# Latent attention entered batch by batch, and its stacked queries and keys fetched by six transfers per quad

## The chip, the cores and the metric

The kernel runs on one core of a Trainium2 chip, in one launch. The metric is the device time of the launch in microseconds (us). TensorE (PE) multiplies matrices and transposes, VectorE (DVE) and ScalarE (ACT) read its results, GpSimd (POOL) works on SBUF only, and SyncE (SP) issues the DMA transfers. The engines run apart and wait for each other by semaphores.

## The reference

Four pairs of layers act on x, which is 4 batches of 512 tokens of 128 numbers. Each pair is a cross attention to a context of 77 tokens and a feed-forward layer of its own kind. What this change touches is the end of the third cross attention and the beginning of the third feed-forward layer, which is a block of latent attention and experts:

```python
x = x + jnp.tanh(g_xattn[2]) * _L2_xattn_ref(_layernorm(x, axis=-1), ctx_1024, ctx_1024, ...)
x = x + jnp.tanh(g_ffn[2]) * _L2_ffn_ref(_layernorm(x, axis=-1), ...)

def _rmsnorm(x, g):
    return x * jax.lax.rsqrt(jnp.mean(x * x, axis=-1, keepdims=True) + EPS) * g

def _mla(h, Wq, Wdkv, Wuk, Wuv, Wo):          # 16 heads of 8, 64 latents
    q = (h @ Wq).reshape(B, S, HEADS, hd)
    c = h @ Wdkv
    k = (c @ Wuk).reshape(B, S, HEADS, hd)
    v = (c @ Wuv).reshape(B, S, HEADS, hd)
    scores = jnp.einsum('bqhd,bkhd->bhqk', q, k) / jnp.sqrt(jnp.asarray(hd, h.dtype))
    scores = jnp.where(causal, scores, -1000000000.0)
    ...
x = x + _mla(_rmsnorm(x, g1), Wq, Wdkv, Wuk, Wuv, Wo)      # x here is the layer norm y
```

So x is normalized twice on the way in: y is its layer norm, and y's root-mean-square norm goes into the attention.

## The kernel before

The stages run one after the other: X0, F0, X1, F1, X2 (third cross attention), MLA (latent attention), MOE, X3, F3. In a cross attention the 16 tiles of 128 tokens go through a skewed loop over all engines, and POOL's part of it is one multiplication of the probabilities per tile (`normalize`, L1784).

**The way into MLA.** During the last tiles of X2, DVE takes mean and variance of batches 0 to 2 (`early_moments`); batch 3 follows after the last tile (`moments_of_x`). POOL's `root` (L1758) raises variance plus epsilon to the power -1/2. POOL waits for the end of X2 (`starts(pool, MLA)`), then makes the four roots `rstd`. DVE waits for all four, makes the mean square of y for all 16 tiles from `rstd` and the variance (`msq`, L2542 to L2546), normalizes all 16 tiles of x into y (`normed`, L2023), and then y into `xn`, batch by batch (L2021), with the second roots `rrms` that POOL has made meanwhile. After the second roots POOL calls `fill(0)` (L1875, L1876): it clears slot 0 of the stacked queries and copies the heads' signs into slot 0 of the stacked keys, once the small weights (`ld["moe"]`) have landed. TensorE's `prepare(MLA, latents)` waits for the end of X2, runs `keep_warm(18)`, 144 matmuls without a use (L607), and then for each batch transposes `xn` (`turn`, L619), which ACT copies into FT (L1283), and multiplies by the latent weights (L1075); for batch 0 it makes the queries (L1078) and keys (L1080) too. A turn waits for a count of finished normalizations, `s_xn`.

**The stacks.** Queries and keys are fp32 and are split into three bf16 pieces each: the first piece, the rest's first piece, and so on (`split` on POOL, L1889 to L1895, the queries' four operations first, then the keys'). SP writes the pieces of a batch to DRAM (`spill`, L559, 384 KB, once for queries and once for keys) and fetches them again in another order (`stack`, L570). A quad is four heads of a batch; there are 16 quads. In a quad's slot the 72 rows of `keys` and `queries` hold all nine pairs of pieces, so that one matmul over 72 rows gives the fp32 product: row 8(3i + j) + d of `queries` (in U) holds piece j of dimension d, and of `keys` (in W) piece i. A fetch moves 8 rows of 4 KB (four heads of 512 numbers in bf16), 32 KB; there are nine for the queries and nine for the keys, in this order, each on SP's queue. There are four slots (`HOLD`). The fetch of quad n waits for its slot: for the first four quads until POOL's `fill` has prepared it, later until TensorE has done the last product of quad n - 4 (`kq_ps`). The fetch of the first quad waits for the spills too.

**The loop of MLA.** TensorE's `score` (L1136) runs eight steps ahead of `score_by_key` (L1148), a quad is four steps, and the first score of a quad waits until its 18 fetches have landed (`stacked`, L1134). DVE takes the largest of each row (L2567), ACT the exponents (L1673), POOL masks the diagonal; side jobs (`beside`) make the next batch's keys, queries and values in between.

## Time and profile before

| what | us |
|---|---|
| median of 3 runs | 1068.26 (1067.52 to 1071.05) |
| the profiled execution | 1069.67 |
| its span, first to last instruction | 1067.8 |
| last x of X2 written by DVE | 556.45 |
| first score of MLA on TensorE | 593.36 |

The profile is of one execution; times in it are counted from the span's start. TensorE is busy for 87% of the span, DVE 74, ACT 52, POOL 46. The span is best read stage by stage; in the stretch between X2 and MLA, from 556 to 593 us, most engines wait for one. A row of a timeline has start, duration, engine, line, operation, output and inputs with their shapes and a count; what stands in brackets is the idle time before it and what ended that. The granted clock is TensorE's, 1.0 for 2.4 GHz and 0.5 for 1.2 GHz.

### The profile page before, as it was taken

The numbers are of one execution on the slowest core, as the hardware profiler recorded it, in microseconds if no ns is written. First come the engines' busy times: TensorE is split into PE (matmuls) and PEld (weight loads), VectorE is DVE, ScalarE is ACT, GpSimd is POOL, SyncE is SP. The second block draws the span as 40 slices with busy tenths as digits, with TensorE's granted clock in tenths as the row PEclk, the third lists the DMA queues.
The fourth block names the chain that finished last, engine by engine and source line by source line (L and its number), as shares of the span: only waits on it lengthen the run. The fifth ranks groups of instructions, "written<-read, shape, count | busy, mean of one in ns | idle before, by whom it ended". The sixth has DMA issues, their size and how long they took to land.

```text
span 1067.8 us, 19863 instructions
## 1 busy us (share of the span) xinstructions
PE 930.5 (87%) x6481; PEld 664.1 (62%) x6481; DVE 787.7 (74%) x2077; ACT 557.5 (52%) x1493; POOL 488.5 (46%) x451
## 2 busy tenths in 40 slices
PE   6899985888788999789985698999989999989987
PEld 4787533777588999457773243434347677667773
DVE  6889998999767877599984576777734644589962
ACT  4665557886444556534432176666754233455523
POOL 6445553555076763536556667565521500034420
PEclk9999896999789999889998578999999999999989
DMA  9300000000111111300000312221011000000001
GB/s 323 145 1 1 2 5 1 1 1 1 40 45 39 47 46 58 129 1 0 0 1 34 100 61 75 65 78 46 23 50 51 1 1 2 1 1 1 1 1 39
DMA packets 29828, 40.55 MB, mean 38 GB/s; under 512 B 11468, under 2 KB 25036, under 8 KB 29228
## 3 DMA queue, kind: packets, MB, share of 16 engines
q1 hardware_dynamic: 27244, 34.28, 10.0%
q0 software_dynamic: 2496, 5.16, 1.8%
q8 instruction: 48, 0.79, 0.3%
q14 instruction: 40, 0.33, 0.1%
HBM read 31.44 MB, written 7.82 MB: 37 GB/s over the span
## 4 chain that ended last, share of the span: by engine, by line
PE 50%; issue 18%; DVE 14%; POOL 11%; ACT 3%; DMA 2%; SPq 1%; DVEq 0%; POOLq 0%; ACTq 0%
PE ps L901 7%; PE ps L794 7%; POOL att L1784 6%; PE ps L1164 4%; PE ps L830 4%; PE ps L820 4%; PE ps L1136 4%; PE ps L1148 3%; PE ps L767 3%; PE ps L913 3%; PE ps L746 2%; DVE x L2470 2%; DVE stats L1995 2%; DVE rs L2118 1%; POOL rstd L1758 1%
## 5 line engine op out<-in xcount | busy, mean ns | idle before, releaser
L1784 POOL TENSOR_TENSOR att<-att,ri 128x1232 f32<-128x1232 f32 x64 | 169.2, 2643 | 205.3 <-DVE ri L2124 205.3
L794 PE MATMUL ps<-VW,PT 128*128 128x128 f32 (+3 forms) x1280 | 157.6, 278 | 17.5 <-DVE x L2139 15.8
L794 PEld LDWEIGHTS ps<-VW,PT 128*128 128x128 f32 (+1 forms) x1280 | 148.4, 192 | 35.2 <-DVE x L2139 28.3
L1367 ACT ACTIVATE PT<-ps 128x512 f32<-128x512 f32 x128 | 70.5, 594 | 89.7 <-PE ps L767 89.0
L767 PE MATMUL ps<-W,att 128*128 128x128 f32 (+1 forms) x640 | 86.5, 281 | 16.2 <-POOL att L1784 14.7
L1758 POOL TENSOR_TENSOR rstd<-ve,minus_half 128x4 f32<-128x4 f32 x38 | 38.8, 1037 | 117.6 <-DVE ve L2010 96.6
L830 PEld LDWEIGHTS ps<-U,att 128*128 128x128 f32 x512 | 67.3, 194 | 33.7 <-issue 29.6
L767 PEld LDWEIGHTS ps<-W,att 128*128 128x128 f32 (+1 forms) x640 | 72.4, 143 | 22.6 <-POOL att L1784 15.8
L2567 DVE CUSTOM_DVE_ANT_0 C<-ps,cmaskb 128x512 bf16<-128x512 f32 (+1 forms) x128 | 71.1, 555 | 20.4 <-PE ps L1136 17.6
L2567 DVE CUSTOM_DVE_ANT_0 U<-ps,cmaskb 128x384 bf16<-128x384 f32 (+1 forms) x128 | 53.9, 421 | 43.4 <-PE ps L1136 43.4
L901 PE MATMUL ps<-PT,att 128*128 128x128 f32 x624 | 80.9, 285 | 4.2 <-issue 2.8
L2118 DVE TENSOR_REDUCE rs<-att 128x16 f32<-128x1232 f32 (+1 forms) x64 | 83.6, 1306 | 1.0 <-ACT att L1353 0.8
L1136 PE MATMUL ps<-W,U 72*128 72x512 bf16 (+3 forms) x256 | 68.5, 345 | 16.3 <-DMA W<-split 9.4
L901 PEld LDWEIGHTS ps<-PT,att 128*128 128x128 f32 x624 | 76.0, 199 | 7.5 <-issue 4.7
L2271 DVE SCALAR_TENSOR_TENSOR U<-ps,w_all,U 128x128 f32<-128x128 f32 x128 | 36.0, 344 | 59.0 <-PE ps L830 58.8
L1415 ACT ACTIVATE att<-ps 128x512 f32<-128x512 f32 x64 | 38.1, 597 | 76.6 <-PE ps L820 76.5
L1148 PE MATMUL ps<-U,W 108*128 108x512 bf16 (+3 forms) x256 | 73.4, 327 | 4.9 <-ACT VW L1673 2.1
L1359 ACT ACTIVATE att<-att 128x1232 f32<-128x1232 f32 x48 | 59.2, 1233 | 34.9 <-DVE att L2110 34.9
L830 PE MATMUL ps<-U,att 128*128 128x128 f32 x512 | 68.5, 279 | 3.1 <-DVE U L2271 2.4
L820 PE MATMUL ps<-FT,U 128*128 128x512 f32 x128 | 65.9, 602 | 0.0
L1841 POOL DMA_INDIRECT PT<-normed,VBD x39 | 42.2, 1083 | 39.7 <-DVE VBD L2374 28.1
L1441 ACT ACTIVATE FT<-ps,att 128x128 f32<-128x128 f32 x156 | 44.5, 367 | 27.0 <-PE ps L901 26.9
(429 smaller groups left out, 2129.8 us busy)
## 6 DMA issues: line engine op xcount, KB each, us to landing
U<-in_ffn SPq DMA_DIRECT2D x1, 6176.0 KB, 23.3
U<-split SPq DMA_DIRECT2D x144, 32.0 KB
W<-split SPq DMA_DIRECT2D x144, 32.0 KB
W<-in_packed SPq DMA_DIRECT2D x1, 2162.5 KB, 23.3
U<-in_ffn SPq DMA_DIRECT2D x1, 2060.0 KB, 9.7
U<-in_moe SPq DMA_DIRECT2D x1, 2048.0 KB, 7.4
split<-VBD SPq DMA_DIRECT2D x4, 384.0 KB, 2.9
split<-W SPq DMA_DIRECT2D x4, 384.0 KB, 2.7
```

Source lines behind the costliest of these rows:

```text
L767: q = pe.transpose(ps[0:m, (3 if s == X2 else 4) + k, (c % 4) * P:(c % 4 + 1) * P], att[:, 2 + t.slot(2), c * P:c * P + m], ident)
L794: q = mm(attended(s, t), PT[0:m, t.slot(2), c, :], batch(VW, t.group)[0:m, c * D:(c + 1) * D], start=(c == 0), stop=(c == NC - 1))
L820: mm(ps[:, u % 2, :], W1M[:, e, j * P:(j + 1) * P], FT[:, cols(c)], start=True, stop=True)\
L830: t = mm(ps[:, 4 + e % 2, i * D:(i + 1) * D], hh[:, u % 2, i * P:(i + 1) * P], W2M[:, e, j, :], start=(j == 0 and i == 0), stop=(j == J2 - ...
L901: t = mm(ps[:, 2 + 2 * k + a, c * P:(c + 1) * P], chosen1[:, k, at:at + P], pickedT[:, k, :], start=True, stop=True)
L1136: mm(ps[:, 2 * (t % RINGS), 0:(i + 1) * P], queries[0:STACK, n % HOLD, g, i * P:(i + 1) * P], keys[0:STACK, n % HOLD, g, 0:(i + 1) * P], s ...
L1148: mm(ps[:, 2 * (t % RINGS) + 1, 0:S - j * P], keys[0:rows, n % HOLD, g, j * P:(j + 1) * P], queries[0:rows, n % HOLD, g, j * P:S], start=T ...
L1359: go(att[:, 2 + t.slot(2), :], att[:, t.slot(2), :], ACT.Exp, scale=scale).then_inc(expd, 1)
L1367: go(PT[:, t.slot(2), 4 * k:4 * k + 4, :].rearrange("p c n -> p (c n)"), ps[:, k0 + k, :], ACT.Copy).then_inc(probsT, 1)
L1784: tt(p, p, over_keys(ri[:, t.slot(2), :]), ALU.mult).then_inc(probs, 1)
L2118: v.tensor_reduce(rs[:, t.slot(2), 0:n], heads(att[:, 2 + t.slot(2), :])[:, 0:n, :], AX.X, ALU.add)\
L2567: v.tensor_tensor_reduce(unused[t % 2][:, 0:z], ps[:, 2 * (t % RINGS), 0:z], visible[:, S - z:S], -1.0, -NEG, ALU.add, ALU.min, nm[:, n % ...
```

## The change

First, the way into MLA goes by batch. POOL makes the roots of batches 0 to 2 ahead of its wait for the end of X2, and `fill(0)` already ahead of X2's loop, behind the first scores of X2 and the load of the weights. DVE makes the mean squares of batches 0 to 2 and, after batch 0's y, those of batch 3; then it takes turns: y of batch b + 1, `xn` of batch b. The counts that `turn` and DVE wait for follow that order, and a later count of the semaphore `scratch` is moved on by two. Second, `keep_warm` at MLA runs 8 turns (64 matmuls) instead of 18. Third, `stack` fetches three pieces at once: for each i one transfer of 24 rows of 4 KB, 96 KB, so three for the queries and three for the keys. On the side of DRAM the queries' transfer has three blocks of 8 rows, one per piece; the keys' transfer reads the same block of 8 rows three times (`to_broadcast`).

```diff
--- before.py
+++ after.py
@@ -78,7 +78,7 @@
 SHARES = [(h, r, min(KEYS, r + P - (h * KEYS + r) % P)) for h in range(H)
           for r in (0, P - h * KEYS % P) if r < KEYS]
 
-WARM = {MLA: 18, F3: 10}
+WARM = {MLA: 8, F3: 10}
 FOLDS = 3 * H
 BY_DVE = FOLDS // 3
 EARLY = 3
@@ -564,11 +564,15 @@
                 b, c = divmod(n, 4)
                 sp.wait_ge((k_spilled, q_spilled)[side], 16 * (b + 1))
                 for i in range(PIECES):
-                    for j in range(PIECES):
-                        at = HD * (PIECES * i + j)
-                        src = split2[side, b, (i, j)[side], 32 * c:32 * c + 32, :].rearrange("(d g) n -> d g n", g=WAYS)
-                        sp.dma_start((keys, queries)[side][at:at + HD, n % HOLD, :, :], src)\
-                            .then_inc(stacked[n % HOLD], 16)
+                    at = HD * PIECES * i
+                    to = (keys, queries)[side][at:at + HD * PIECES, n % HOLD, :, :]
+                    rows = slice(32 * c, 32 * c + 32)
+                    if side == 1:
+                        src = split2[side, b, :, rows, :].rearrange("j (d g) n -> j d g n", g=WAYS)
+                    else:
+                        src = split2[side, b, i:i + 1, rows, :].rearrange("j (d g) n -> j d g n", g=WAYS)\
+                            .to_broadcast([PIECES, HD, WAYS, S])
+                    sp.dma_start(to, src).then_inc(stacked[n % HOLD], 16)
 
             spill(1, 0)
             spill(0, 0)
@@ -622,7 +626,6 @@
             def prepare(s, after):
 
                 starts(pe, s)
-                first = B if s == MLA else 0
                 ahead = 1 if turn_bank(s, 1) != 7 else 0
                 if s in WARM:
                     pe.wait_ge(turned_sb, TURN0[s] + 1)
@@ -632,7 +635,7 @@
                         if b == 0 and ahead:
 
                             pe.wait_ge(turned_sb, TURN0[s] + 1)
-                        turn(TURN0[s] + b, ROUND0[s] + first + b + 1, s=s, b=b)
+                        turn(TURN0[s] + b, ROUND0[s] + (min(2 * b + 3, B + b + 1) if s == MLA else b + 1), s=s, b=b)
                     if after is not None and b >= ahead:
                         after(b - ahead)
 
@@ -1131,7 +1134,7 @@
                 n, g = divmod(step, WAYS)
                 t, i = WAYS * step + way, TB - 1 - way
                 if g == 0 and way == 0:
-                    pe.wait_ge(stacked[n % HOLD], 16 * 2 * PIECES * PIECES * (n // HOLD + 1))
+                    pe.wait_ge(stacked[n % HOLD], 16 * 2 * PIECES * (n // HOLD + 1))
                 wait(pe, qk_max, t - RINGS + 1)
                 mm(ps[:, 2 * (t % RINGS), 0:(i + 1) * P], queries[0:STACK, n % HOLD, g, i * P:(i + 1) * P],
                    keys[0:STACK, n % HOLD, g, 0:(i + 1) * P], start=True, stop=True).then_inc(qk_ps, 1)
@@ -1862,12 +1865,6 @@
             for b in range(B):
                 add_routed(b)
             roots(X2)
-            cross(X2)
-            starts(pool, MLA)
-            roots(MLA)
-            for b in range(B):
-                root(ROUND0[MLA] + B + b, b, msq, rrms)
-            pool.wait_ge(ld["moe"], 32)
 
             def fill(r):
 
@@ -1875,7 +1872,16 @@
                 pool.memset(queries[:, r, :, :], 0.0).then_inc(rows_zero, 1)
                 pool.tensor_copy(keys[:, r, :, :], chosen_row.unsqueeze(2).to_broadcast([P, WAYS, S]))\
                     .then_inc(rows_zero, 1)
+            pool.wait_ge(ld["moe"], 32)
+            pool.wait_ge(scores, tiles_before(X2) + 3)
             fill(0)
+            cross(X2)
+            for b in range(B - 1):
+                root(ROUND0[MLA] + b, b)
+            starts(pool, MLA)
+            root(ROUND0[MLA] + B - 1, B - 1)
+            for b in range(B):
+                root(ROUND0[MLA] + B + b, b, msq, rrms)
 
             def split(side, b, ops):
 
@@ -2538,16 +2544,24 @@
             n0 = ROUND0[MLA]
             moments_of_x(MLA, EARLY)
 
-            dve.wait_ge(s_rstd, n0 + B)
-            tt(msq[:, :], rstd[:, :], rstd[:, :], ALU.mult).then_inc(scratch, 1)
-            dve.wait_ge(scratch, 1)
-            tt(msq[:, :], msq[:, :], mv[:, :, 1], ALU.mult).then_inc(scratch, 1)
-            dve.wait_ge(scratch, 2)
-            ts(msq[:, :], msq[:, :], RMS_EPS, None, ALU.add).then_inc(s_ve, B)
+            def mean_squares(at, k, rounds):
+                dve.wait_ge(s_rstd, n0 + k)
+                tt(msq[:, at], rstd[:, at], rstd[:, at], ALU.mult).then_inc(scratch, 1)
+                dve.wait_ge(scratch, 2 * rounds - 1)
+                tt(msq[:, at], msq[:, at], mv[:, at, 1], ALU.mult).then_inc(scratch, 1)
+                dve.wait_ge(scratch, 2 * rounds)
+
+            mean_squares(slice(0, 3 * TB), B - 1, 1)
+            ts(msq[:, 0:3 * TB], msq[:, 0:3 * TB], RMS_EPS, None, ALU.add).then_inc(s_ve, B - 1)
+            normed(n0, None, rows_of(x, 0), rows_of(y, 0), 0)
+            mean_squares(slice(3 * TB, NT), B, 2)
+            ts(msq[:, 3 * TB:NT], msq[:, 3 * TB:NT], RMS_EPS, None, ALU.add).then_inc(s_ve, 1)
             for b in range(B):
-                normed(n0 + b, None, rows_of(x, b), rows_of(y, b), b)
-            dve.wait_ge(s_xn, TB * (n0 + B))
-            norm_y(MLA, n0 + B, rrms)
+                if b + 1 < B:
+                    normed(n0 + b + 1, None, rows_of(x, b + 1), rows_of(y, b + 1), b + 1)
+                nth = TURN0[MLA] + b
+                dve.wait_ge(s_xn, TB * (n0 + min(2 * b + 2, B + b)))
+                normed(n0 + B + b, nth, rows_of(y, b), xn_of(nth), b, rms=rrms)
 
 
             v.memset(visible[:, 0:S - P], 0.0).then_inc(mask_set, 1)
@@ -2584,7 +2598,7 @@
                     tt(yb, yb, ps[:, 7, :].rearrange("p (i d) -> p i d", d=D), ALU.add)\
                         .then_inc(x_new, 1)
                     dve.wait_ge(x_new, XNEW0[MLA] + n + 1)
-                    moments(ROUND0[MOE] + n, rows_of(y, n), n, rms=n + 3)
+                    moments(ROUND0[MOE] + n, rows_of(y, n), n, rms=n + 5)
                 elif name == "route":
                     dve.wait_ge(extra_ps, put(name, n))
                     v.tensor_copy(GM[:, 0, n * TB:(n + 1) * TB, :],
```

DVE's order, from the moments of the last batch on (`msq` holds the mean squares, U is y, PT and xn_s are the two buffers of `xn`), before:

```order
L2010 TENSOR_SCALAR ve<-mv 128x4
L2542 TENSOR_TENSOR msq<-rstd 128x16
L2544 TENSOR_TENSOR msq<-msq,mv 128x16
L2546 TENSOR_SCALAR msq<-msq 128x16
L2023 TENSOR_SCALAR U<-x,mv,rstd 128x128 x16
L2021 TENSOR_SCALAR PT<-U,rrms 128x128 x4
L2021 TENSOR_SCALAR xn_s<-U,rrms 128x128 x4
```

And now:

```order
L2016 TENSOR_SCALAR ve<-mv 128x4
L2549 TENSOR_TENSOR msq<-rstd 128x12
L2551 TENSOR_TENSOR msq<-msq,mv 128x12
L2555 TENSOR_SCALAR msq<-msq 128x12
L2029 TENSOR_SCALAR U<-x,mv,rstd 128x128 x4
L2549 TENSOR_TENSOR msq<-rstd 128x4
L2551 TENSOR_TENSOR msq<-msq,mv 128x4
L2558 TENSOR_SCALAR msq<-msq 128x4
L2029 TENSOR_SCALAR U<-x,mv,rstd 128x128 x4
L2027 TENSOR_SCALAR PT<-U,rrms 128x128 x4
L2029 TENSOR_SCALAR U<-x,mv,rstd 128x128 x4
L2027 TENSOR_SCALAR xn_s<-U,rrms 128x128 x4
```

Ahead of batch 0's `xn` (the first PT) stand now eight normalizations of x and six small operations, where sixteen and three stood.

POOL's order around the loop of X2 (its multiplications left out; `x_new` is the wait for the end of X2, `var_eps` for variances, U and W hold the slots), before:

```order
...
L1758 TENSOR_TENSOR rstd<-ve,minus_half 128x4 [waits var_eps,x_new]
L1758 TENSOR_TENSOR rstd<-ve,minus_half 128x4 [waits var_eps] x3
L1758 TENSOR_TENSOR rrms<-msq,minus_half 128x4 [waits var_eps] x4
L1875 MEMSET U 128x2048 [waits loaded_moe]
L1876 CAST W<-U 128x2048
L1889 CAST VBD<-W 128x512 [waits q_flat]
```

And now:

```order
L1872 MEMSET U 128x2048 [waits scores,loaded_moe]
L1873 CAST W<-U 128x2048
...
L1761 TENSOR_TENSOR rstd<-ve,minus_half 128x4 [waits var_eps] x3
L1761 TENSOR_TENSOR rstd<-ve,minus_half 128x4 [waits var_eps,x_new]
L1761 TENSOR_TENSOR rrms<-msq,minus_half 128x4 [waits var_eps] x4
L1895 CAST VBD<-W 128x512 [waits q_flat]
```

The memset and the cast stand ahead of the loop now, three roots ahead of the wait for `x_new`, and the split of the queries right behind the second roots.

SP's order at the first quad, before:

```order
L559 DMA split<-VBD 128x3x512 [waits q_split]
L559 DMA split<-W 128x3x512 [waits k_split]
L570 DMA U<-split 8x2048 [waits q_spilled,rows_zero]
L570 DMA U<-split 8x2048 x8
L570 DMA W<-split 8x2048 [waits k_spilled]
L570 DMA W<-split 8x2048 x8
```

And now:

```order
L559 DMA split<-VBD 128x3x512 [waits q_split]
L559 DMA split<-W 128x3x512 [waits k_split]
L575 DMA U<-split 24x1x2048 [waits q_spilled,rows_zero]
L575 DMA U<-split 24x1x2048 x2
L575 DMA W<-split 24x1x2048 [waits k_spilled]
L575 DMA W<-split 24x1x2048 x2
```

The waits stand where they stood; behind each there are three transfers of 24 rows instead of nine of 8.

## Rows read from the trace of the kernel before

**Rows 1.** Timeline of DVE (start us, us, operation [idle before]), X2 and MLA

```profile
...
456.16 1.44 DVE L2110 TENSOR_TENSOR att<-att,mx 128x1232 f32<-128x1232 f32 x1
...
560.84 0.17 DVE L2542 TENSOR_TENSOR msq<-rstd 128x16 f32<-128x16 f32 x1 [2.52 <-POOL rstd L1758]
...
561.42 4.18 DVE L2023 TENSOR_SCALAR U<-x,mv,rstd 128x128 f32<-128x128 f32 x16
565.64 4.05 DVE L2021 TENSOR_SCALAR PT<-U,rrms 128x128 f32<-128x128 f32 x4
569.61 0.86 DVE L2021 TENSOR_SCALAR xn_s<-U,rrms 128x128 f32<-128x128 f32 x4
...
```

**Rows 2.** Timeline of POOL in the same two stretches

```profile
...
461.92 3.35 POOL L1784 TENSOR_TENSOR att<-att,ri 128x1232 f32<-128x1232 f32 x1 [20.37 <-DVE ri L2124]
...
556.87 3.94 POOL L1758 TENSOR_TENSOR rstd<-ve,minus_half 128x4 f32<-128x4 f32 x4 [4.49 <-DVE x L2139]
...
565.73 1.80 POOL L1875 MEMSET U<- 128x2048 bf16 x1
567.48 1.93 POOL L1876 CAST W<-U 128x2048 bf16<-128x2048 f32 x1
...
```

**Rows 3.** Timeline of TensorE's matmuls, way into MLA

```profile
...
556.99 8.20 PE L607 MATMUL ps<-identb 128*128 128x128 bf16 x144 [0.59 <-issue]
569.75 1.11 PE L619 MATMUL ps<-W,PT 128*128 128x128 f32 x4 [4.56 <-DVE PT L2021]
571.72 1.97 PE L1075 MATMUL ps<-FT,W 128*64 128x512 f32 x2 [0.86 <-ACT FT L1283]
573.62 2.08 PE L1078 MATMUL ps<-FT,U 128*128 128x512 f32 x2
...
576.98 1.07 PE L1075 MATMUL ps<-FT,W 128*64 128x512 f32 x2 [0.78 <-ACT FT L1283]
577.98 1.12 PE L1080 MATMUL ps<-C,U 64*128 64x512 f32 x2
579.03 0.66 PE L619 MATMUL ps<-W,PT 128*128 128x128 f32 x4
...
593.36 1.12 PE L1136 MATMUL ps<-W,U 72*128 72x512 bf16 x3 [9.38 <-DMA W<-split]
...
```

**Rows 4.** Two stretches: busy times by engine, granted clock (PEclk), DMA share, GB/s

```profile
...
565.20:569.70 4.50, 0.00 (x0) 0.00 (x0) 4.46 (x7) 0.00 (x0) 4.21 (x3) 0.91 0.00 0
569.70:572.00 2.30, 1.40 (x5) 1.00 (x6) 1.65 (x8) 0.69 (x1) 0.00 (x0) 0.50 0.00 0
...
```

**Rows 5.** Timeline of SP's queue: DMA issues of latent attention

```profile
...
584.35 0.38 SPq L559 DMA_DIRECT2D split<-W  x1
584.85 3.69 SPq L570 DMA_DIRECT2D U<-split  x9
...
622.42 2.99 SPq L570 DMA_DIRECT2D U<-split  x9
...
632.16 2.98 SPq L570 DMA_DIRECT2D U<-split  x9
...
748.05 2.97 SPq L570 DMA_DIRECT2D U<-split  x9
...
```

**Rows 6.** Chain of waits: the last fetch before the first score

```profile
...
591.31 1.91 DMA W<-split
...
```

**Rows 7.** The page's DMA issues: count, KB each, us to landing

```profile
...
U<-in_moe SPq DMA_DIRECT2D x1, 2048.0 KB, 7.4
...
split<-W SPq DMA_DIRECT2D x4, 384.0 KB, 2.7
```

**Rows 8.** DMA view, 126 to 150 us, the 25 copies of the values

```profile
...
DMA packets 5134, 0.18 MB, mean 8 GB/s; under 512 B 5132, under 2 KB 5132, under 8 KB 5132
...
```

**Rows 9.** DMA view, 796 to 800 us

```profile
...
U<-in_rope SPq DMA_DIRECT2D x1, 512.0 KB, 3.7
```

**Rows 10.** DMA view, 598 to 610 us: packets, MB, share of 16 engines

```profile
...
q1 hardware_dynamic: 558, 1.15, 32.2%
...
```

## Prediction

> **What bounds the kernel now.** I read the chain of waits first, between the last tiles of the third cross attention (X2) and the first score of latent attention (MLA). It never leaves one thread there: each engine has one piece of work, and the next waits for it. So a microsecond taken out between 556.4 and 593.4 us is a microsecond of the kernel, as long as the piece behind it does not wait for something else. From 558.32 us, where DVE has written the last batch's variance, DVE waits 2.52 us for POOL's four roots, does three small operations, 16 normalizations of x (4.18 us) and only then batch 0's four second normalizations, and these take 4.05 us where the next four take 0.86 [rows 1]. The 4.05 us are those in which POOL runs its memset and its cast, the call `fill(0)` [rows 2]. TensorE has ended its keep-warm loop at 565.19 us and waits until 569.75; the clock falls towards the end of that idle time (mean 0.91 of 2.4 GHz, then 0.50, the 1.2 GHz level), and the transposes, latents and queries on the path run at half speed [rows 3, 4]. From 584.35 us SP issues the second spill and then 18 fetches, and the last of them lands 1.9 us after its issue; the first score starts at 593.36 [rows 3, 5, 6].
>
> **Part one, the way in by batch: minus 7.0 us.** Before, from 558.32 us to the transposes: 2.52 + 0.58 + 4.18 + 4.05, in all 11.4 us [rows 1]. After: the wait for POOL goes, because the roots of batches 0 to 2 stand ahead of POOL's wait for X2's end, and POOL was idle for 4.49 us just there [rows 2]; a root takes 3.94 / 4 = 0.99 us. DVE then does three small operations (0.58), batch 0's four normalizations (4.18 / 4 = 1.05), three small operations again for the last batch (0.58), batch 1's four (1.05), and batch 0's second four at the free price of 0.86. That is 4.1 us; with 0.2 us for the waits between them, 4.3, so the first transposes start at about 562.7 us. POOL keeps up: the last batch's root ends at 558.32 + 0.99 = 559.3, the first of the second roots at 560.3, and DVE wants that at 561.6. Batches 2 and 3 follow while TensorE is busy with 0 and 1. The gain is 11.4 - 4.3 = 7.1; I take 7.0. From the copied queries on, POOL's two splits run as before, so everything up to the second spill moves with it. The fills 1 to 3, which stay behind the splits, still end before they are wanted.
>
> **Part two, the shorter keep-warm loop and the clock: minus 2.3 us.** 144 matmuls took 8.20 us, so 64 take 3.64 and end at about 560.6 [rows 3]. The idle time to 562.7 is then 2.1 us instead of 4.56. Before, the clock held for 0.82 x 4.5 = 3.7 us of its idle time (0.91 is 82% at 1.0 and the rest at 0.5) [rows 4], so I let it hold now. Then the transposes cost 0.66 instead of 1.11, the latents 1.07 instead of 1.97, the queries 1.12 instead of 2.08 us [rows 3], together 2.3. If it falls, this term is zero; these are the ends. The later fall, in TensorE's long wait for the stacks, stays.
>
> **Part three, fill(0) at the start of X2: plus 0.7 us.** It costs 1.80 + 1.93 us of POOL. There POOL is idle for 20.37 us until its first normalization at 461.92 [rows 2], so POOL itself has room; and the load that it waits for is issued before X2 and takes 7.4 us [rows 7]. But it starts with the first scores, at about 453.2, and ends at about 456.9, while DVE wants to start a tensor-tensor operation at 456.16 [rows 1]. The trace of before has no such pair. The nearest row is DVE's batch 0, which was held to the end of the fill [rows 1, 2]; so I hold the operation to the end of the cast, 0.7 us; the ends are 0 and the cast's 1.93. The Trainium skill says in "SBUF — State Buffer", section "SBUF: two separate sides", that DVE and GpSimd share one port pair as an exclusive lock, that a DVE operation with two SBUF inputs is kept out only by a GpSimd operation that reads SBUF, and that the loser blocks for the whole instruction. By that the memset is free and the cast costs the same 0.7; no row here shows this pair, and rows 1 agree for the other kind of operation.
>
> **Part four, six fetches per quad instead of eighteen.** The issues are cheap, 0.3 to 0.4 us each: 6.4 us for eighteen [rows 5, 6], 2.1 for six. The question is what a 96 KB fetch costs in the queues. The trace shows how many DMA engines a transfer gets. The 25 small copies of the values (77, 51, 26, 77, 25, 52, ... rows of four 32-byte pieces, 1232 rows in all) give 4928 data packets and, in 5132, 204 completions [rows 8]. 204 is the sum of the largest divisors up to 16 of the outermost sizes (77 gives 11, 51 gives 3, 53 gives 1; a single row counts by its four pieces). So a transfer of 8 rows gets 8 engines, one row each. In the change the outermost size is 24 on the side of SBUF and 3 on that of HBM (3 x 8 rows); 3 is the largest number that divides both. I therefore take three engines, always the same three, with eight 4 KB rows each; no row shows a transfer with unequal sides.
>
> The price of rows that queue: 512 KB on 16 engines is 8 rows of 4 KB per engine and lands 3.7 us after its issue; 2048 KB is 32 times 4 KB per engine and lands after 7.4 [rows 7, 9]. So one more 4 KB costs (7.4 - 3.7) / 24 = 0.154 us, and the fixed part is 2.5. A quad's six fetches put 48 rows on each of the three: 2.5 + 48 x 0.154 = 9.9 us from first issue to last landing, where now it is 6.4 + 1.9 = 8.3. At the start the spill goes ahead: 0.5 + 9.9 + 0.2 after the second spill's issue, 10.7 with the semaphore, against 593.36 - 584.35 = 9.0. **Plus 1.7 us.** Later each quad's fetch is covered by the time in which the matmuls work through another quad: the issues of successive quads lie 9.7 us apart in the first pair and 11.4 in the mean of eleven [rows 5]. 9.9 us is just over the first, and TensorE wants the first score some 0.5 us before the next issue; three or four close quads lose 0.5 us or a little more. **Plus 2.0 us** (0 to 4).
>
> The Trainium skill, "DMA: Bandwidth & Descriptors", section "Why a DMA increments its semaphore by 16 and not by 1", states the rule as: the largest number up to 16 that divides the slowest dimension of both access patterns, and on this kind of queue the lowest-numbered engines. It speaks against this change; the 204 completions agree, and for unequal sides no run here shows it.
>
> **Sum.** -7.0 - 2.3 + 0.7 + 1.7 + 2.0 = -4.9 us. The profiled execution took 1069.67 us (span 1067.8 and 1.9 around it), so it would take 1064.8; the median of the three runs, 1068.26, becomes 1063.4.
>
> **The rivals.**
> (a) The clock falls in the 2.1 us after the shorter loop. For it: TensorE's other waits lost the clock. Against it: it lasted 3.7 us in the same place. Part two is lost: 1063.4 + 2.3 = 1065.7.
> (b) A 96 KB fetch is spread over eight engines or more, by its 24 rows. For it: every 8-row transfer was. Against it: the divisors. Then the second half of the stack is issued when the spill has landed (2.7 us [rows 7]), takes 1.0 us to issue and 1.9 to land: 5.7 with the semaphore instead of 9.0, and no quad waits: -7.0 - 2.3 + 0.7 - 3.3 = -11.9, so 1056.4.
> (c) The other side: the three engines take longer per row, and every quad waits for its fetch. The rows of the stacks now take 0.322 x 16 x 12 us / 281 (1.15 MB of 4 KB) = 0.22 us each [rows 10], though they are single and not queued. At 0.22 a quad needs 2.5 + 48 x 0.22 = 13.1 us; the eleven later issues lie 125.6 us apart and would need about 144. That is 18 us, with 4.8 at the start and 1 in quads 1 to 3: -8.6 + 23.8 = +15, so 1083. It decides from about 0.185 us per row on; there start and quads together eat the 8.6 us of the other parts. For it speaks that the price of 0.154 comes from loads on 16 engines, against it that these ran in queues as the new ones will.
> (d) The change does not do what it says: DVE waits for a root or a batch in another place, and only the fill's 3.2 us come back. -3.2 + 0.7 + 1.7 + 2.0 = +1.2, with the clock lost: about 1069.
>
> **How the numbers follow.** Forecast 0.45, (a) 0.15, (b) 0.20, (c) 0.12, (d) 0.08. A measurement can tell about 0.3% (3.2 us) from no change. The forecast lies 4.9 us below, with ends of the unknown costs some 2 us on either side, so four fifths of it are faster; of (a) two fifths, of (b) all. Faster 0.64, same 0.24 (the rest of the forecast and of (a), half of (d), a little of (c)), slower 0.12. The range reaches from (b), 1055, to 1069; it leaves out most of (c).
>
> **What would show it.** Right: DVE's second four for batch 0 take 0.9 us and end at about 562.7 (less what X2 lost); granted clock 1.0 from there to the latents; 3 completions per stack fetch and about 8 us between the first and the last landing of a quad; the first score 10.7 us after the second spill's issue. Wrong: 8 or more completions per fetch (b), a clock of 0.5 at the first transposes (a), waits of TensorE's score line for the stacks in most quads (c).

## The result and the profile after

The changed kernel takes 1072.99 us (median of 16 runs, 1070.03 to 1078.62), the kernel before on the same chip 1069.73 (16 runs, 1064.48 to 1072.49). The ratio is 1.0035, with a 95% interval of 1.0019 to 1.005: slower by a third of a per cent, where 1063.4 us, faster by half a per cent, was forecast. The profiled execution of after took 1073.3 us (span 1071.3), 3.6 more than that of before, so the two traces can be set against each other piece by piece. Five points divide them, each a row of a timeline: the last x of X2, the first transposes of the way in, the second spill's issue, the first and the last score.

| stretch, us | before | after | difference |
|---|---|---|---|
| start to last x of X2 | 556.45 | 558.30 | +1.85 |
| last x to first transposes | 13.30 | 5.92 | -7.38 |
| first transposes to second spill | 14.60 | 13.37 | -1.23 |
| second spill to first score | 9.01 | 10.95 | +1.94 |
| first score to end of last score | 174.01 | 184.96 | +10.95 |
| last score to the end | 300.39 | 297.76 | -2.63 |

The last row is no effect of the change: over the kernels below it lies between 297.5 and 300.5 us without following any edit. Of the first row, 1.30 us stand already ahead of X2's first scores (454.51 against 453.21 us for DVE's first operation on them). Single executions of one kernel differ by as much, so the stretches are read for where the time went and the medians for how much it is. The change gains 8.6 us on the way in and loses 12.9 from the stacks on.

The way in, DVE of after, timeline (the columns are those of [rows 1]). At the start of X2, the tensor-tensor operation that took 1.44 us beside nothing takes 2.02; from the last x on, y and `xn` now take turns:

```profile
457.46 2.02 DVE L2116 TENSOR_TENSOR att<-att,mx 128x1232 f32<-128x1232 f32 x1
...
558.30 0.35 DVE L2145 SCALAR_TENSOR_TENSOR x<-ps,tg,x 128x128 f32<-128x128 f32 x1 [2.23 <-PE ps L797]
...
560.64 1.11 DVE L2029 TENSOR_SCALAR U<-x,mv,rstd 128x128 f32<-128x128 f32 x4
...
562.13 1.11 DVE L2029 TENSOR_SCALAR U<-x,mv,rstd 128x128 f32<-128x128 f32 x4
563.27 0.89 DVE L2027 TENSOR_SCALAR PT<-U,rrms 128x128 f32<-128x128 f32 x4
```

TensorE of after, the same stretch (compare [rows 3]):

```profile
558.84 3.73 PE L611 MATMUL ps<-identb 128*128 128x128 bf16 x64 [0.58 <-issue]
564.22 0.66 PE L623 MATMUL ps<-W,PT 128*128 128x128 f32 x4 [1.65 <-DVE PT L2027]
565.74 1.54 PE L1078 MATMUL ps<-FT,W 128*64 128x512 f32 x2 [0.86 <-ACT FT L1286]
567.21 2.08 PE L1081 MATMUL ps<-FT,U 128*128 128x512 f32 x2
569.07 0.87 PE L623 MATMUL ps<-W,xn_s 128*128 128x128 f32 x4
...
588.54 1.12 PE L1139 MATMUL ps<-W,U 72*128 72x512 bf16 x3 [10.82 <-DMA W<-split]
```

The transposes ran at full clock (0.66), and the clock fell within the first latents (1.54; 1.07 is their time at 2.4 GHz, 1.97 at 1.2). The last row is the first score, 10.8 us behind its stacks. SP's queue of after (compare [rows 5]):

```profile
577.59 0.38 SPq L559 DMA_DIRECT2D split<-W  x1
578.09 2.22 SPq L575 DMA_DIRECT2D U<-split  x3
580.36 2.53 SPq L575 DMA_DIRECT2D W<-split  x3
```

Three issues take 2.2 to 2.5 us where nine took 3.0 to 3.7. And TensorE's waits between 560 and 800 us, by line and by what was waited for (us in total, times, longest), after:

```profile
PE ps L1139 <- DMA W<-split: 18.6, 7, 10.8
PE ps L1139 <- DVE VBD L2581: 5.9, 13, 2.0
```

and before:

```profile
PE ps L1136 <- DMA W<-split: 9.4, 1, 9.4
PE ps L1136 <- DVE VBD L2567: 6.1, 13, 2.0
```

Before, the stacks are waited for once, at the start. After, six later quads wait as well, 18.6 - 10.8 = 7.8 us in all, 0.7 to 1.9 each. That isn't all of the 10.95. The busy times and granted clock (the column after POOL's) of five stretches and of the whole loop, after. The stretches begin within 0.4 us of the first score of quads 4, 5, 6, 12 and 15, counted from 0; that of quad 12 reaches 2 us into quad 13:

```profile
627.47:638.89 11.42, 9.97 (x77) 4.30 (x76) 7.46 (x36) 7.94 (x27) 6.28 (x13) 1.00 0.14 52
638.89:653.25 14.36, 13.95 (x78) 5.65 (x79) 7.24 (x33) 8.27 (x20) 9.87 (x13) 0.76 0.12 43
653.25:664.47 11.22, 8.23 (x68) 3.01 (x65) 7.72 (x36) 7.08 (x18) 8.24 (x16) 1.00 0.32 113
726.10:740.88 14.78, 13.70 (x102) 7.09 (x102) 8.82 (x38) 8.87 (x28) 5.66 (x10) 0.88 0.11 42
762.01:773.27 11.26, 11.03 (x78) 4.83 (x79) 6.88 (x31) 6.79 (x17) 4.70 (x6) 0.85 0.01 3
588.58:773.27 184.69, 165.61 (x1061) 70.58 (x1062) 124.69 (x552) 107.26 (x285) 103.25 (x163) 0.83 0.17 62
```

and the same stretches before:

```profile
631.34:641.46 10.12, 9.73 (x80) 4.31 (x76) 7.41 (x34) 7.64 (x26) 6.02 (x10) 1.00 0.20 59
641.46:653.58 12.12, 11.40 (x84) 4.80 (x81) 7.53 (x35) 8.47 (x22) 9.88 (x15) 1.00 0.17 51
653.58:666.08 12.50, 10.54 (x66) 3.65 (x63) 7.13 (x33) 6.55 (x17) 7.74 (x13) 0.73 0.34 110
723.70:736.94 13.24, 12.29 (x102) 6.08 (x99) 9.31 (x42) 8.82 (x29) 6.66 (x14) 1.00 0.17 52
756.54:767.15 10.61, 10.04 (x83) 4.69 (x80) 7.23 (x33) 7.57 (x19) 5.58 (x10) 1.00 0.01 3
593.40:767.15 173.75, 160.71 (x1062) 68.52 (x1062) 124.22 (x552) 105.95 (x285) 105.25 (x164) 0.85 0.22 65
```

Quads 5, 12 and 15 follow a wait for a stack (1.1, 1.9 and 1.4 us). Where the clock was 1.00 it is now 0.76, 0.88 and 0.85, and the same products keep TensorE busy longer. Quad 6 went the other way: it follows no wait, and the clock that fell in it before (0.73) now holds (1.00), which gives 2.3 us of busy time back. On balance TensorE is busy over the loop for 165.6 us instead of 160.7 (+4.9) and idle for 19.1 instead of 13.0 (+6.0): the waits themselves, and behind them slower quads.

The page's DMA issues of after show the spills (KB each, median us to landing; on the page of before these are 2.9 and 2.7, the second in [rows 7]):

```profile
split<-VBD SPq DMA_DIRECT2D x4, 384.0 KB, 5.3
split<-W SPq DMA_DIRECT2D x4, 384.0 KB, 7.2
```

### The profile page after: what moved, and what is told of

It is laid out like the page before. It is cut to its first block, busy times and chain, and to the rows that moved or that the text cites. A ratio compares the mean times of both kernels' runs of the same rounds, so it can differ in the third digit from the quotient of the medians.

```text
span 1071.3 us, 19495 instructions
## 1 busy us (share of the span) xinstructions
PE 928.9 (87%) x6401; PEld 663.5 (62%) x6401; DVE 787.3 (73%) x2080; ACT 559.0 (52%) x1493; POOL 488.1 (46%) x451
## 4 chain that ended last, share of the span: by engine, by line
PE 27%; issue 11%; POOL 5%; DMA 5%; DVE 5%; ACT 3%; SPq 2%; POOLq 0%; DVEq 0%; ACTq 0%
DMA W<-split 5%; POOL att L1787 4%; PE ps L833 4%; PE ps L823 4%; PE ps L1139 3%; PE ps L797 3%; PE ps L1167 3%; PE ps L1151 2%; SPq L575 2%; PE ps L770 1%; DVE rs L2124 1%; DVE mx L2107 1%; PE ps L749 1%; PE ps L1253 1%; PE ps L1260 1%
## 5 line engine op out<-in xcount | busy, mean ns | idle before, releaser
L1787 POOL TENSOR_TENSOR att<-att,ri 128x1232 f32<-128x1232 f32 x64 | 169.2, 2643 | 191.8 <-DVE ri L2130 191.8
L1139 PE MATMUL ps<-W,U 72*128 72x512 bf16 (+3 forms) x256 | 71.6, 356 | 25.5 <-DMA W<-split 18.6
L1139 PEld LDWEIGHTS ps<-W,U 72*128 72x128 bf16 x256 | 26.0, 107 | 62.8 <-DVE VBD L2581 29.9
```

The source lines that it names most:

```text
L1139: mm(ps[:, 2 * (t % RINGS), 0:(i + 1) * P], queries[0:STACK, n % HOLD, g, i * P:(i + 1) * P], keys[0:STACK, n % HOLD, g, 0:(i + 1) * P], s ...
L1787: tt(p, p, over_keys(ri[:, t.slot(2), :]), ALU.mult).then_inc(probs, 1)
```

## The experiments

The theory after the result (A): the loss is the large fetch. A fetch whose two sides have 24 and 3 as outermost counts is served by three DMA engines, on which its rows queue. Rival B: the fetches matter little, and the way in's gain is lost to the clock, to the early fill or to an earlier start that runs into a later wait. Rival C: three engines are not the point; a fetch of 96 KB, or its longer issue, is slow. Ten kernels ran; every time is a median, beside that of the kernel before on the same chip.

| kernel | this, us | before, us | ratio, 95% interval | to transposes | to 2nd spill | to 1st score | scores |
|---|---|---|---|---|---|---|---|
| changed kernel | 1072.99 | 1069.73 | 1.0035 (1.0019 to 1.005) | 5.92 | 13.37 | 10.95 | 184.96 |
| e1_eighteen | 1059.97 | 1069.13 | 0.9915 (0.9894 to 0.9936) | 5.93 | 12.92 | 9.21 | 174.91 |
| e2_six_alone | 1081.98 | 1069.13 | 1.0125 (1.0096 to 1.0154) | 13.30 | 14.59 | 11.00 | 186.21 |
| e3_rows_by_d | 1057.68 | 1069.13 | 0.9906 (0.9883 to 0.9928) | 5.93 | 13.12 | 7.40 | 172.85 |
| e4_eighteen_warm11 | 1059.75 | 1069.13 | 0.9906 (0.9886 to 0.9926) | 5.93 | 12.27 | 9.49 | 172.61 |
| e5_by_d_warm11 | 1057.42 | 1070.12 | 0.9881 (0.9862 to 0.99) | 5.93 | 12.27 | 7.55 | 170.74 |
| e6_fill_back | 1059.52 | 1070.12 | 0.9889 (0.9873 to 0.9906) | 5.92 | 15.38 | 8.76 | 173.95 |
| e7_twelve_three | 1088.17 | 1070.12 | 1.0157 (1.0135 to 1.018) | 5.93 | 12.26 | 12.57 | 197.71 |
| e8_twelve_four | 1073.19 | 1070.12 | 1.0026 (1.0009 to 1.0044) | 5.93 | 13.31 | 11.14 | 186.17 |
| e9_warm_at_stack | 1058.70 | 1068.30 | 0.9913 (0.989 to 0.9936) | 5.93 | 12.27 | 7.36 | 173.52 |

The last four columns are the stretches of the first table, from the last x of X2 on, read in each kernel's trace; that is one execution, which lies up to 4.2 us from the kernel's median.

### The two parts apart

**e1_eighteen**: the changed kernel with the old fetches.

```diff
-                    at = HD * PIECES * i
-                    ... one fetch of 24 rows
+                    for j in range(PIECES):
+                        at = HD * (PIECES * i + j)
+                        ... one fetch of 8 rows
```

> The changed kernel with the kernel before's eighteen fetches of 32 KB a quad put back; way in by batch, the early fill and 64 warming products stay. Theory A (the six large fetches lose the time, because each of them is served by three DMA engines and the later quads wait for them): the way in's gain is left over, 1061 to 1064 us, no later quad waits for its stack, the first score comes 9.0 us after the second spill's issue. Rival B (the gain of the way in is lost to the cold clock, to the fill in the second cross block or to the earlier start of the quads, and the fetches matter little): 1069 to 1073 us.

**e2_six_alone**: the kernel before with the diff of `stack` and of the count that `score` waits for, and nothing else.

> The kernel before with the six fetches of 96 KB a quad alone; the way in, the fill's place and the 144 warming products are those of before. Theory A: about +1.9 us at the first quad and +8 in the later ones, 1078 to 1081 us, with seven waits of TensorE for stacks. Rival B: the fetches cost only the start's +1.7 to +2, 1070 to 1073 us, and the later waits don't come, since the quads start as late as before.

e1 is 9.2 us faster than before, e2 12.9 us slower; together -9.2 + 12.9 = +3.7, and the change as a whole gave +3.3. The two parts add up. TensorE's waits for the stacks, e1 and e2:

```profile
PE ps L1135 <- DMA W<-split: 8.9, 1, 8.9
```

```profile
PE ps L1140 <- DMA W<-split: 20.2, 8, 11.4
```

With eighteen fetches the later quads never wait, though they start 6.9 us earlier than before; with six they wait, though they start later than before. So B falls: neither the earlier start nor the clock on the way in makes the quads wait. In e2 the first score comes 11.0 us after the second spill instead of 9.0, and the scores take 186.2 instead of 174.0 us. e1 was faster than theory A's range and e2 slower than either theory's, each by one microsecond; the expected +8 for the later quads still had no room for the clock.

### How many engines, at the same size

**e3_rows_by_d**: the same six fetches, with the rows in another order. Row 24 i + 3 d + j takes the place of 24 i + 8 j + d on both sides, so the product over the 72 rows is the same sum.

```diff
-  src = split2[side, b, :, rows, :].rearrange("j (d g) n -> j d g n", g=WAYS)
+  src = split2[side, b, :, rows, :].rearrange("j (d g) n -> d j g n", g=WAYS)
...
-      .to_broadcast([PIECES, HD, WAYS, S])
+      .to_broadcast([HD, PIECES, WAYS, S])
```

> The changed kernel, still with six fetches of 96 KB, but the 24 rows of a fetch ordered by channel first and piece second, for queries and keys alike, so that the outermost counts of its two sides are 24 and 8 in place of 24 and 3; what is computed is the same. Theory A (three engines serve a fetch because 3 is the outermost count): eight engines serve it, 8 completions a fetch, the first score comes 6 to 7 us after the second spill's issue, no later quad waits, 1057 to 1062 us. Rival C (the size of a fetch or the longer issue of 0.7 us each is what costs, not the number of engines): landings stay above 5 us, later quads wait, 1070 us or more.

e3 takes 11.5 us less than the kernel before, where the change takes 3.3 more; between the two only the order of the rows differs. The size is the same, the number of issues is the same, and an issue takes nearly the same (0.642 against 0.674 us in the median). What differs is the number of completions. The DMA view from 555 to 800 us counts small packets, the completions among them; after, then e3:

```profile
DMA packets 5815, 12.85 MB, mean 52 GB/s; under 512 B 416, under 2 KB 3488, under 8 KB 5792
```

```profile
DMA packets 6584, 15.51 MB, mean 63 GB/s; under 512 B 928, under 2 KB 4000, under 8 KB 6432
```

416 is 96 fetches x 3 + 128 for the eight spills on 16 engines; 928 is 96 x 8 + 128 + 32 for two more loads that fall into e3's window. The Trainium skill ("DMA: Bandwidth & Descriptors", section "Why a DMA increments its semaphore by 16 and not by 1") says the largest number up to 16 that divides the slowest dimension of both sides. It holds here for unequal sides, 24 and 3 as well as 24 and 8. In e3 the scores' waits for stacks are again one, the first:

```profile
PE ps L1139 <- DMA W<-split: 7.1, 1, 7.1
```

It was 7.4 us from the spill to the first score, a little over the 6 to 7 expected. In the packets of quad 4, the 144 rows of after run from 1.52 to 9.71 us after the first issue and those of e3 from 1.45 to 6.25, with a median of 0.159 us a row in both; 48 rows one behind the other are 7.6 us at that price and 8.3 at after's mean of 0.172 us, and from the first to the last it was 8.2. The packets show the engines in a second way: over quads 4 to 14, the mean number of rows under way at once was 2.8 to 3.0 in after and 5.1 to 7.4 in e3. That is A, with the number in it.

### Twelve fetches: where the theory was too short

**e7_twelve_three** and **e8_twelve_four** cut each fetch in two by channels. In e7 the piece is outermost (12 and 3), in e8 the channel (12 and 4).

```diff
+  for e in range(2):
+      at = HD * PIECES * i + HD * PIECES // 2 * e
+      rows = slice(32 * c + 16 * e, 32 * c + 16 * e + 16)
+      src = ... "j (d g) n -> j d g n"   # e8: "-> d j g n"
+      sp.dma_start(to, src).then_inc(stacked[n % HOLD], 16)
```

> The changed kernel with each of the six fetches cut in two (twelve of 48 KB a quad, 12 rows each, half of the channels), piece outermost as in the change, so that 3 still is the largest number that divides both outermost counts. Theory A (what counts is how many rows queue on one DMA engine): 4 rows on each of three engines twelve times are again 48 rows, the first score comes 10.5 to 11 us after the second spill's issue, the later quads wait 7 to 9 us in all, 1070 to 1074 us. Rival C (a fetch of 96 KB is slow because of its size): half of the extra time goes, 1064 to 1067 us.

> The same twelve fetches of 48 KB, with the channel outermost: 12 rows on the one side, 4 times 3 on the other, so that 4 divides both. Theory A: four engines with 36 rows each a quad; by the rows of the change (10.95 us at the start with 48 rows, 0.159 us a row) the first score comes about 9.0 us after the second spill's issue, and no later quad waits, 1058 to 1062 us. Rival C: as the kernel with twelve fetches and three engines.

Both expectations of A missed, by 14 and by 11 us, and C's were no better: halving the size made it no better in e8 and worse in e7. TensorE's waits for the stacks, e7 and e8:

```profile
PE ps L1140 <- DMA W<-split: 31.0, 10, 12.9
```

```profile
PE ps L1140 <- DMA W<-split: 17.8, 7, 10.9
```

The queue of SP shows a cost that was left out. A quad's fetches in e7, then in e8:

```profile
618.02 4.30 SPq L576 DMA_DIRECT2D U<-split  x6
622.37 4.26 SPq L576 DMA_DIRECT2D W<-split  x6
```

```profile
617.52 3.83 SPq L576 DMA_DIRECT2D U<-split  x6
621.39 3.80 SPq L576 DMA_DIRECT2D W<-split  x6
```

An issue of 12 rows takes 0.67 us in e7 and 0.60 in e8, hardly less than one of 24 rows, and twice the 0.295 us of the 8-row fetches of before. Twelve of them need 8.6 and 7.7 us, and the last rows end 11.5 and 9.8 us after the first issue. In after the last issue stands 3.6 us behind the first and the rows need 6.1 more: the engines' queues are late. In e8 it is the issues: the last stands 7.1 us behind the first, and the rows end 2.7 us later. In e7 the run doesn't tell the two apart: the last issue stands 7.9 us behind the first, but 2.7 to 2.8 rows are under way at once, nearly as many as in after, and a row takes 0.195 us in the mean. Neither expectation had a price for the issues. So a quad's stack is set by two chains, the issues and the fullest engine's rows. Estimates from the first row (1.5 us after the first issue, 1.4 in e8) and after's 0.172 us a row are 9.8 us for the rows and 10.1 for the issues in e7, 7.6 and 9.0 in e8. The longer of the two is below what was measured, 11.5 and 9.8, so it is a lower bound.

**e10_flat_source** measures what an issue depends on.

```diff
-  src = ... "j (d g) n -> d j g n"   # queries; keys: the same with to_broadcast
+  src = split2[side, b, i, 0:HD * PIECES * WAYS, :].rearrange("(d g) n -> d g n", g=WAYS)
```

> A measurement of the issue alone. As the kernel with rows by channel and 88 warming products, but each of the six fetches reads 24 rows of 4 KB that lie one behind the other in HBM, the first 24 of its piece, whichever the quad: the scores are computed from the wrong rows, only sizes and counts stay. So both sides have 24 as the outermost count and the source has two levels in place of three. In the runs so far an issue of 8 rows with a source of two levels took 0.295 us, one of 12 or 24 rows with a source of three levels 0.60 to 0.68. Theory L (the levels of the source set the issue): about 0.3 us an issue. Rival N (the number of rows or completions sets it): 0.6 us or more. If the rule of the largest common divisor up to 16 holds, there are 12 completions a fetch (1152 for the stacks).

SP's issues of a quad in e10, as against 2.0 us for three in e3:

```profile
614.22 1.13 SPq L570 DMA_DIRECT2D U<-split  x3
615.40 1.18 SPq L570 DMA_DIRECT2D W<-split  x3
```

0.36 us in the median with 24 rows and a source of two levels, 0.64 with 24 rows and three levels, 0.30 with 8 rows and two levels. The levels are most of it, the rows little; in e10 the source of a fetch is also one unbroken block, and that this adds nothing isn't shown. The small packets are 1312 = 96 x 12 + 160, so 24 and 24 gave 12 engines. Its time, 1058.88 us in a single run, is no faster than e5: the start, 7.3 us, is by then no matter of issues.

### The clock on the way in

**e4_eighteen_warm11** is e1 with `WARM = {MLA: 11}`, 88 products; **e5_by_d_warm11** is e3 with the same.

> As the first of these four (eighteen fetches, way in by batch), with 88 warming products in place of 64, so that TensorE is busy until the first transposes of the way in. If the clock falls between the warming's end and the latents because the warming is too short, the latent and query products of the first batch run at 1.0 to 1.1 us in place of 1.5 to 2.1, and the spills and with them the end come 1.5 to 2 us earlier than in that kernel: 1060 to 1062 us. If it falls all the same, nothing changes: within 1 us of it.

> The changed kernel with the fetches' rows ordered by channel first (eight engines) and 88 warming products in place of 64: the two edits that the first four runs point to. The order alone gave 1057.7 us, with the second spill issued 13.1 us after the first transposes; with 88 products it was 12.3 there. So 0.8 us less, 1056 to 1058 us, which times can't tell from the order alone; the trace should show latents and queries of the first batch at 1.07 and 1.12 us and the second spill 12.3 us after the first transposes. Rival: the wait for the stacks takes the gain back, and the first score comes as late after the transposes as without the edit (20.5 us).

In the times neither can be told from its partner. In the traces the effect is plain: from the first transposes to the second spill it is 12.26 to 13.37 us in the five kernels with 64 products (after, e1, e3, e7, e8) and 12.27 in the four with 88 and the early fill (e4, e5, e9, e10). With 64 the clock falls somewhere in the first latents, the queries or the second transposes, or, in e7, not at all; with 88 there is 0.3 us of idle time ahead of the transposes, and it holds until the latents are done. The first latents and the queries of e4:

```profile
565.25 1.07 PE L1074 MATMUL ps<-FT,W 128*64 128x512 f32 x2 [0.86 <-ACT FT L1282]
566.25 1.13 PE L1077 MATMUL ps<-FT,U 128*128 128x512 f32 x2
```

The gain was 0.65 us in e4, less than the 1.5 to 2 expected, because e1 had lost only the queries and the second transposes; of that 0.28 went into the later stacks. e5 has both edits, took 1057.42 us, and has the lowest ratio to before of all, 0.9881, though its interval overlaps those of e1, e3, e4, e6 and e9.

### The fill

**e6_fill_back** is e5 with `fill(0)` behind the second roots, where it was before.

```diff
-            pool.wait_ge(ld["moe"], 32)
-            pool.wait_ge(scores, tiles_before(X2) + 3)
-            fill(0)
             cross(X2)
...
                 root(ROUND0[MLA] + B + b, b, msq, rrms)
+            pool.wait_ge(ld["moe"], 32)
+            fill(0)
```

> As the one before, with the fill of the first stack's place put back behind the second roots, where the kernel before has it. If POOL's fill holds DVE (as the 4.05 us of four normalizations in place of 0.86 before the change say), the operation in the second cross block that took 2.02 us takes 1.44 again, and the second normalizations of the second batch, which now lie beside the fill, are held for some 3 us; the keys and the second spill come 1 to 2 us later, 1056.5 to 1059 us. If the 4.05 us had another cause, the second spill comes no later and only the 0.58 us are gained.

The operation in X2 takes 1.44 us again. On the way in, DVE's timeline of e6, with POOL's fill at 564.27 to 567.95 us:

```profile
563.11 1.11 DVE L2028 TENSOR_SCALAR U<-x,mv,rstd 128x128 f32<-128x128 f32 x4
564.25 4.35 DVE L2026 TENSOR_SCALAR xn_s<-U,rrms 128x128 f32<-128x128 f32 x4
568.52 3.35 DVE L2028 TENSOR_SCALAR U<-x,mv,rstd 128x128 f32<-128x128 f32 x4
```

Four normalizations take 4.35 us instead of 0.87, as they did beside the fill before [rows 1, 2], and the next four 3.35 beside POOL's split. TensorE waits for them, the clock falls, and the second spill comes 3.1 us later than in e5. That is more than the 1 to 2 us expected, since the expectation left the clock out. It shows that POOL's fill holds DVE. What its place ahead of X2 is worth is less sure: these traces give 2.5 us up to the second spill (3.1 less the 0.6 in X2), and the medians differ by 2.1, from four runs each that overlap (1055.59 to 1059.68 us in e5, 1058.08 to 1063.76 in e6).

### What a wait does to the clock

**e9_warm_at_stack** is e5 with `keep_warm(13)` behind `prepare(MLA, latents)`.

> The best kernel so far (rows by channel, 88 warming products) with 104 more warming products between the last latents and the first score, where TensorE waits 7.9 us for the first stacks. It asks what such a wait costs besides its own length. In every kernel so far the granted clock of the first three quads is 0.50 to 0.65. Theory W (the idle wait ahead of a quad is what lowers its clock): the first three quads run at 1.0, their products take half, and they become bound by VectorE's 6.5 to 7.5 us a quad, so the first four quads take 31 to 34 us in place of 37.7 and the whole 1050 to 1055 us. Rival V (the clock is low there because the first quads leave TensorE idle in short pieces anyway): 0.50 to 0.65 stays, 1056 to 1058 us.

Windows of e9: the products without a use, the rest of the wait, the first quad.

```profile
577.50:583.40 5.90, 5.90 (x105) 5.76 (x104) 0.00 (x0) 0.59 (x1) 5.84 (x5) 1.00 0.43 137
583.40:586.00 2.60, 0.68 (x4) 0.22 (x3) 0.23 (x1) 0.00 (x0) 2.60 (x2) 1.00 0.42 137
585.07:594.00 8.93, 6.69 (x24) 3.24 (x24) 6.54 (x29) 1.05 (x8) 6.24 (x10) 0.71 0.44 141
```

The first scores ran at full clock (0.65 us for three instead of 1.12), and the clock fell all the same within the first quad, in which TensorE waits for DVE between the scores. The quad took 8.93 us, as in e5 (8.91), and the first four together 37.9 (37.7 in e5), so V's forecast came and W's didn't; the time, 1058.70 us, is 0.7 above V's range and no faster than e5. That the loop's own short waits are the reason fits the rows, but no run varied them.

It doesn't contradict the quads above. There the loop was full: ahead of fourteen of the seventeen waits counted next, the quad before ran at 1.00. Read from the first score of a quad to that of the next, the twelve traces hold seventeen waits of 1.1 to 3.5 us for the stack of a later quad, all in after, e2, e7 and e8, and the quad behind ran at 0.56 to 0.88 every time. The shorter waits there, up to 0.9 us, left it at 1.00. In the eight kernels in which no later quad waits, the same quads (4, 5, 7, 8, 11, 12 and 15) are at 1.00 throughout, e3 among them, which differs from after only in the order of the rows. From the first to the last score TensorE is busy for 156.2 to 161.1 us in those eight and for 165.0 to 169.2 us in the four with waits. Quads 6, 9, 10 and 13 can fall below 1.00 without any wait for a stack, and why is not known.

## Why the prediction was wrong

**Part one, -7.0: right.** Last x to transposes went from 13.30 to 5.92 us, -7.4. The roots, the mean squares and the free price of 0.86 (0.89 measured) came as worked out, and e1 gives parts one to three together as 9.2 us in the median, where they add up to 8.6.

**Part two, -2.3: half.** The change gave 1.2; rival (a) is half true. The transposes did run at 0.66 us, as forecast. The step that failed is that the idle time was counted to the transposes only. Behind them TensorE waits another 0.86 us for ACT's copy, and from the latents on the clock fell, in four of the five kernels with 64 products. In e7 the same work and the same waits kept it (1.07 us for the latents, 1.12 for the queries), so with 64 products it is not certain either way. With 88 the 2.3 us come in full (14.60 - 12.27).

**Part three, +0.7: right** (+0.6: 2.02 against 1.44 us).

**Part four, the engines: right.** Three completions a fetch, 0.159 us a row in the median (0.172 in the mean) where 0.154 was derived, and 8.2 us from a quad's first row to its last where about 8 were forecast. The start cost 1.94 us, forecast 1.7. The issues were mis-sized: not 0.3 to 0.4 us but 0.67. In the change it didn't show, since the rows' queue ends later; in e8 it decided, and in e7 it may have.

**Part four, the later quads, +2.0 (0 to 4): the step that failed.** They cost 10.95. The fetch was sized nearly right: the quads that wait start 10.2 to 11.1 us after their first issue, where 9.9 and 0.2 were forecast. Two things were wrong with what it was compared to. First, three or four close quads at 0.5 us or a little more was a guess beside a mean of 11.4 us; six quads waited, 1.3 us on average, because the short ones are a good deal shorter than the mean. From the quads' lengths in before nearly half of the waiting could have been seen: counted between first scores, quads 4, 7 and 14 last 10.1, 9.4 and 9.3 us, and the stack of the next is issued 0.6 us after such a quad's start, so that 10.2 us for the fetch are 0.7, 1.4 and 1.5 us too long. Behind these three, after waited 1.1, 0.7 and 1.4 us. The last of the three did not stand among the distances between issues at all, since no issue follows quad 15's. Quad 12's stack had 10.0 us before and waited 1.9; those of quads 7 and 11 had 12.4 and 10.9, and their waits (1.8 and 0.8) could not be read from before. Second, the sum held the waits alone. TensorE's clock falls behind the longer ones, and over the loop the same products took 4.9 us more. Such a term was in no rival for the loop, though [rows 3, 4] showed what a wait does to the clock on the way in.

**The rivals.** (c) named the right place and the right sign and gave 1083, by a dearer row and a wait in every quad, where six waited. Its break-even point (0.185 us a row; its own terms give some 0.195) was wrong, because it rested on the same comparison: at 0.159 the loop already ate the gain. (b) was not what the change does, but it priced what it could do: 1056.4 forecast for eight engines, 1057.68 measured in e3. That it came so near is in part luck: it put 3.3 us on an earlier first score, with 1.0 us for three issues where e3's took 2.4, and e3 gained 1.6 there. (d) did not come: DVE's operations ran in the order drawn, without a wait up to batch 0's `xn`. The chances contain a slip: four fifths of 0.45, two fifths of 0.15 and 0.20 make 0.62 for faster, not 0.64.

**What stays open.** Why an issue with three levels costs twice as much, and why 0.60 with four engines and 0.67 with three, was not taken further. Nor were the clock's falls in quads without a wait, and the 3 us by which the end of the program differs from run to run.

## What to carry to other kernels

Before merging DMA transfers, work out how many engines each will get from the outermost counts of both sides, and put the largest common divisor outermost; the order of rows was worth 15 us here, at no cost. Then price a group of transfers by the longer of two chains, its issues and the rows on its fullest engine, as the least that it can take, and compare this with the shortest of the stretches that must hide it, counted from when the issue is released, not with the mean. A wait put into a full TensorE loop costs its length, and behind the seventeen longer ones of these runs (1.1 to 3.5 us) a slower clock came on top.

## What the hardware showed beyond what was expected

- An issue on SP's queue took 0.295 us for 8 rows and 0.364 for 24 when the source had two levels, and 0.60 to 0.68 when it had three, for 12 rows as for 24. (The source with 24 rows and two levels was also one unbroken block.)
- From the first issue to the first row it was 0.9 us with two levels (before and e10) and 1.4 to 1.5 with three.
- Spills of 384 KB on 16 engines landed after 5.3 and 7.2 us, not 2.9 and 2.7, when they were issued behind stacks that fill three engines; behind stacks on eight engines they landed after 3.0 and 2.7. Here a transfer over all engines was as late as the fullest ones. The Trainium skill ("DMA: Bandwidth & Descriptors", section "Why a DMA increments its semaphore by 16 and not by 1") says that on this kind of queue a transfer uses the lowest-numbered engines; the landings agree with that, though no row names an engine.
